# Three VectorE calls and one TensorE call stand elsewhere in the turn of a six-layer local-attention kernel

## The chip, the cores and the metric

The kernel runs on 1 core of a Trainium2 chip. The metric is the device time of one execution in microseconds. Engines are named as the profile names them: PE is TensorE's matmul, PEld its weight load, DVE is VectorE, ACT is ScalarE, POOL is GpSimd, SP is SyncE with its DMA queue.

## The reference

The program computes two blocks. In each, a normed input goes through two branches, and both are added to it. The change lies in one branch of the first block, a stack of six layers on 16 sequences of 256 tokens and 128 channels:

```python
for i in range(DEPTH):                     # 6
    x = attn_layer(shift_tokens(x), Wqkv[i], q_scale[i], k_scale[i], Wo[i]) + x
    x = ffn_layer(shift_tokens(x), ln_g[i], ln_b[i], W1[i], b1[i], W2[i], b2[i]) + x

def attn_layer(x, Wqkv, qs, ksc, Wo):      # 16 heads of 64
    q, k, v = split(x @ Wqkv)
    q = l2norm(q) * qs;  k = l2norm(k) * ksc
    q = q * cos * scale + rotate_half(q) * sin * scale
    k = k * cos / scale + rotate_half(k) * sin / scale
    sim = q . k * 8 over the own and the previous window of 32, masked
    return (softmax(sim) @ v) @ Wo

def ffn_layer(x, g, bln, W1, b1, W2, b2):
    xn = (x - mean) / sqrt(var + 1e-5) * g + bln
    a, gate = split(xn @ W1 + b1)
    return (a * gelu(gate)) @ W2 + b2
```

Around it stand a branch of attention with random Fourier features (before it in the program) and the second block, linear attention and a mixture of eight experts (after it). The diff does not touch them.

## The kernel before

The program has three phases one after the other, and the change is in the second, `layers_phase`. The residual stream of all 16 sequences stays in SBUF (`XF`, named `stream` in rows). One sequence in one layer is a batch, and there are 6 x 16 = 96 of them. Every engine has a written order of calls, its `turn`, and runs it 100 times: a turn works on several batches at once, each at another stage. In a turn, `n1` is the batch whose q, k and v are projected (written `now` for the last piece of v), `gs` and `ga` are quarter batches (groups) whose scores and whose attention output are computed, `e` is the batch in which the output projection is added to the stream, and `h` is the batch in its feed-forward part. A turn has four blocks, one for each group.

Each call waits on semaphores for the exact step of the other engine that it needs, and an engine runs its calls strictly in the written order. So a call that waits holds up everything written behind it on that engine.

The calls that matter here, with their lines:

- DVE `cosines` (L738) and `sines` (L748) multiply a projected tile in PSUM by the rotary tables. When both have read the tile `PJ[0]` for piece 0, PE may overwrite it: `v1` (PE, L221 to L223, projection of v for `now`) waits for that count, `rot >= following.n * 8 + 2`.
- DVE `sum_squares` (L756) reduces the squares that ACT has made of the same tile. Its results are read in `newton`, in the fourth block.
- DVE `row_max` (L762) reads scores, and PE `shift` (L312) waits for it; DVE `row_sum` (L768, L770) and `norm_out` (L778) finish the softmax of a group.
- DVE `add_residual` (L832, L833, L835) reads the output projection of `e` out of the PSUM tile `X` (`ps_tail`) and adds it to the stream. PE `rstd_rows(h, e)` (L382) writes the row scale of batch `h` into the same tile, and so waits for that read: `pe.wait_ge(resid1, projected.n + 1)`.
- DVE `normalize(h)` (L849) needs `rstd_rows`, ACT `scale_bias` (L574) needs `normalize`, and PE `hidden01(h, n1)` (L388) needs that, and the cosines and sines of piece 1 as well, since it writes their PSUM tile.
- PE `score` (L295 the mask, L304 the products), `pv` (L333), `q_t` (L277), `k_t` (L286), `out_t` (L342), `probs_t` (L321) and `q1` (L221 to L223) are the group's matmuls and the next projection of q.

Of the kernel before, what the change touches and what calls it, by code (L numbers as in the profile page):

```python
# [43 lines left out]
def after(eng, sem, count):  # L44

    if not isinstance(count, int) or count > 0:
        eng.wait_ge(sem, count)
# [19 lines left out]
def layers_phase(nc, layer_qk, layer_w, consts, XF):  # L67

    ctx = ExitStack()
    with ctx:  # L70
# [142 lines left out]
        def _(pe):  # L213
# [94 lines left out]
            def shift(g):  # L308

                if g.live:  # L310
                    pe.wait_ge(nmax, g.n + 1)
                    mm(S[:].rearrange("p (a e) -> p a e", e=DH), IDR[:], NMX[:].unsqueeze(2).broadcast_to((P, 8, DH)), start=False, stop=True,  # L312
                       skip_group_check=True).then_inc(shifted, 1)

            def probs_t(g):

                if g.live:
                    pe.wait_ge(exped, g.n + 1)
                    after(pe, ot_out, g.n)
                    for c in range(4):  # L320
                        last = nc.tensor.transpose(A[:, c * P:(c + 1) * P], E[:, g.k % 2, c * P:(c + 1) * P], IDENT[:])  # L321
                    last.then_inc(pt_mm, 1)

            def pv(g):

                if not g.live:
                    return
                pe.wait_ge(pt_out, g.n + 1)
                pe.wait_ge(v2_in, g.m.n * V2DMA + (V2TILE0 if g.t == 0 else V2DMA))
                for c in range(4):  # L330
                    for w in range(4):
                        o = c * P
                        last = mm(A[WIN * w:WIN * w + WIN, o:o + P], PT[:, o + WIN * w:o + WIN * w + WIN],  # L333
                                  V2[:, 4 * g.t + w, :, 4 * g.half + c, :], start=True, stop=True)
                last.then_inc(pv_mm, 1)
# [40 lines left out]
            def rstd_rows(m, projected):  # L376

                if m.live:
                    pe.wait_ge(diag, m.n + 1)
                    if projected.live:  # L380
                        pe.wait_ge(resid1, projected.n + 1)
                    mm(X[:, 0:N], MEAN[:], DG[:].rearrange("p a b -> p (a b)"), start=True, stop=True).then_inc(bc_mm, 1)  # L382
# [34 lines left out]
            def turn(layer, j):  # L417
                now, n1, n2 = Batch(layer, j), Batch(layer, j + 1), Batch(layer, j + 2)
                w, e, h = Batch(layer, j - 1), Batch(layer, j - 2), Batch(layer, j - 3)
                gt, gs, ga = ([Group(layer, j, s - d) for s in range(4)] for d in (1, 2, 3))  # L420

                score(gs[0])
                pv(ga[0])
                q_t(gt[0])
                shift(gs[0])
                if j == B - 1 and more(layer):
                    pe.wait_ge(split, layer * 6 + 10)
                k0(n1)
                out_t(ga[0])
                k_t(gt[0])  # L430
                v1(now, n1)
                probs_t(gs[0])

                score(gs[1])
                pv(ga[1])
                q_t(gt[1])
                shift(gs[1])
                rstd_rows(h, e)
                q1(n1)
                mean(e)  # L440
                out_t(ga[1])
                k_t(gt[1])
                if j == 3 and (not isinstance(layer, int) or layer > 0):
                    pe.wait_ge(w_in, layer * 16 + 16)
                hidden01(h, n1)
                probs_t(gs[1])
                variance(e)

                score(gs[2])
                pv(ga[2])  # L450
                q_t(gt[2])
                shift(gs[2])
                hidden2(h, e)
                out_t(ga[2])
                k_t(gt[2])
                k1(n1, h)
                mix(h)
                probs_t(gs[2])
                if j == B - 1 and more(layer):
                    pe.wait_ge(split, layer * 6 + 12)  # L460
                v0(n1)

                score(gs[3])
                pv(ga[3])
                q_t(gt[3])
                shift(gs[3])
                if j == B + 1 and more(layer):
                    pe.wait_ge(wo_in, layer * 16 + 32)
                wo_first(w)
                out_t(ga[3])  # L470
                k_t(gt[3])
                if j == B - 2 and more(layer):
                    pe.wait_ge(split, layer * 6 + 8)
                q0(n2)
                probs_t(gs[3])
                wo_second(w)
# [217 lines left out]
        def _(dve):  # L694
# [35 lines left out]
            def cosines(m, i):  # L730

                if not m.live:
                    return
                t, x, b = QK_PIECES[i]
                dve.wait_ge(squared, m.n * 4 + i + 1)
                after(dve, tk_mm if x else tq_mm, m.n * 4 - 6 + 2 * t)
                cos = CS[:, t, x, 0, :].unsqueeze(1).broadcast_to((P, HEADS, DH))
                tt(U[m.p][:, t, x, :].rearrange("p (h e) -> p h e", e=DH), PJ[b][:].rearrange("p (h e) -> p h e", e=DH), cos,  # L738
                   ALU.mult).then_inc(rot, 1)
# [10 lines left out]
            def sum_squares(m, i):  # L750

                if m.live:
                    dve.wait_ge(squared, m.n * 4 + i + 1)
                    if i == 0:
                        after(dve, arg_qk, m.n)
                    nc.vector.reduce_sum(SS[:, 16 * i:16 * i + 16], SQ[:].rearrange("p (h e) -> p h e", e=DH), AX).then_inc(sumsq, 1)  # L756
# [7 lines left out]
            def row_sum(g):  # L764

                if g.live:
                    dve.wait_ge(exped, g.n + 1)
                    nc.vector.reduce_sum(SM[:], E[:, g.k % 2, :].rearrange("p (a e) -> p a e", e=DH), AX).then_inc(esum, 1)  # L768
                    dve.wait_ge(esum, g.n + 1)
                    nc.vector.reciprocal(RS[:], SM[:]).then_inc(rsum, 1)  # L770

            def norm_out(g):

                if g.live:
                    dve.wait_ge(pv_mm, g.n + 1)
                    after(dve, ot_mm, g.n)
                    dve.wait_ge(rsum, g.n + 1)
                    tt(O[:].rearrange("p (a e) -> p a e", e=DH), A[:].rearrange("p (a e) -> p a e", e=DH),  # L778
                       RS[:].unsqueeze(2).broadcast_to((P, 8, DH)), ALU.mult).then_inc(o_norm, 1)
# [84 lines left out]
            def turn(layer, j):  # L864
                n1, w, e, h = Batch(layer, j + 1), Batch(layer, j - 1), Batch(layer, j - 2), Batch(layer, j - 3)
                gs, ga = ([Group(layer, j, s - d) for s in range(4)] for d in (2, 3))

                row_max(gs[0])
                norm_out(ga[0])
                cosines(n1, 0)  # L870
                sines(n1, 0)
                sum_squares(n1, 0)
                add_residual(e)
                row_sum(gs[0])

                sum_squares(n1, 1)
                row_max(gs[1])
                norm_out(ga[1])
                normalize(h)
                cosines(n1, 1)  # L880
                sines(n1, 1)
                center(e)
                row_sum(gs[1])
                variance_arg(e)
                if j == B - 1 and more(layer):
                    divide(layer + 1, 2, proj_v, layer * B * 2 + 2 * B)
                if j == B - 2 and more(layer):
                    divide(layer + 1, 0, proj_qk, layer * B * 4 + 4 * B - 1)

                sum_squares(n1, 2)  # L890
                row_max(gs[2])
                norm_out(ga[2])
                glu(h, 0)
                glu(h, 1)
                cosines(n1, 2)
                glu(h, 2)
                sines(n1, 2)
                row_sum(gs[2])

                finish(h)  # L900
                sum_squares(n1, 3)
                row_max(gs[3])
                norm_out(ga[3])
                newton(n1, e)
                cosines(n1, 3)
                sines(n1, 3)
                rstd_diag(e, n1)
                row_sum(gs[3])
                if j == B - 2 and more(layer):
                    divide(layer + 1, 1, proj_qk, layer * B * 4 + 4 * B)  # L910
                    tables(layer + 1)
# [1193 lines left out]
```

## Time and profile before

| | |
|---|---|
| time, median of 3 runs | 4691.14 us (4690.97 to 4697.8) |
| the profiled execution's own time | 4690.97 us |
| its span | 4689.2 us |
| PE busy | 4405.3 us (94%) |
| PEld busy | 3464.9 us (74%) |
| DVE busy | 3646.9 us (78%) |
| ACT busy | 3019.9 us (64%) |
| POOL busy | 1787.4 us (38%) |
| mean granted TensorE clock | 0.967 |

The span runs from the first to the last instruction, and the execution's own time is 1.8 us more. Shares are over all three phases. The layers phase runs from about 570 us to about 4050 us of the span, and its turns repeat every 34.9 us, but for those in which the weights of the next layer are taken over. One turn in the middle, read row by row, stands for nearly all of them.

### The profile page before, as it was taken

The page shows a single profiled execution, that of the slowest core. Times are in us where ns is not written, and L with a number is a line of the kernel's source. Part 1 is how long each engine was busy: PE and PEld are TensorE (multiplying, and loading weights), DVE is VectorE, ACT ScalarE, POOL GpSimd, SP SyncE. Part 2 cuts the span into 40 slices and gives each one's busy share as a digit, 9 for nine tenths or more (in the row PEclk, how much of TensorE's full clock was granted, in tenths as well). Part 3 has the DMA queues.
Part 4 walks back from the last instruction along what each step waited for, and adds up shares of the span by engine and source line. Part 5 has one row for each costly group of instructions (what it writes and reads, how often), then busy time and mean ns, then how long its engine had stood idle before and what let it go on. Part 6 is the DMA issues. An engine that isn't in the chain of part 4 may idle for free. (4 is left out here: it accounts for less than half of the span.)

```text
span 4689.2 us, 118293 instructions
## 1 busy us (share of the span) xinstructions
PE 4405.3 (94%) x45408; PEld 3464.9 (74%) x45408; DVE 3646.9 (78%) x6437; ACT 3019.9 (64%) x4718; POOL 1787.4 (38%) x966
## 2 busy tenths in 40 slices
PE   6999689999999999999999999999999999689999
PEld 2333268887888878888788887888878888478878
DVE  6877588888888888888888888888888888466554
ACT  5777457776777766776677676767767776233333
POOL 0000155554455545555455554555545555000000
PEclk9998799999999999999999999999999999789999
DMA  0000122222322222222222222222222222100000
GB/s 29 6 5 5 48 60 60 54 60 52 82 56 60 61 54 76 60 61 53 72 64 61 54 58 71 67 54 58 61 71 65 53 60 60 55 8 7 7 7 5
DMA packets 132797, 229.65 MB, mean 49 GB/s; under 512 B 29080, under 2 KB 33824, under 8 KB 131104
## 3 DMA queue, kind: packets, MB, share of 16 engines
q1 hardware_dynamic: 132256, 222.28, 18.2%
q8 instruction: 359, 5.88, 0.5%
q14 instruction: 182, 1.49, 0.1%
HBM read 29.23 MB, written 4.19 MB: 7 GB/s over the span
## 5 line engine op out<-in xcount | busy, mean ns | idle before, releaser
L660 POOL TENSOR_TENSOR qk_rotated<-qk_rotated,rotary_sines 128x1024 f32<-128x1024 f32 x384 | 922.8, 2403 | 1615.6 <-DVE rotary_sines L748 1615.6
L671 POOL TENSOR_TENSOR qk_rotated<-qk_rotated,rnorm 128x1024 f32<-128x1024 f32 x384 | 732.6, 1908 | 7.4
L509 ACT ACTIVATE q_t<-ps_qk_t 128x512 f32<-128x512 f32 x384 | 229.4, 597 | 568.9 <-PE ps_qk_t L277 568.9
L756 DVE TENSOR_REDUCE qk_sumsq<-qk_squared 128x16 f32<-128x1024 f32 x384 | 464.8, 1210 | 140.0 <-ACT qk_squared L502 140.0
L221 PE MATMUL ps_proj<-qkv_w_hi,x_shifted_hi 128*128 128x512 f32 x1152 | 510.7, 443 | 40.1 <-DVE qkv_w_lo L716 24.0
L738 DVE TENSOR_TENSOR qk_rotated<-ps_proj,rotary_scaled 128x1024 f32<-128x1024 f32 x384 | 467.7, 1218 | 7.6 <-ACT qk_squared L502 4.4
L748 DVE TENSOR_TENSOR rotary_sines<-ps_proj,rotary_scaled 128x1024 f32<-128x1024 f32 x384 | 466.5, 1215 | 1.7 <-POOL qk_rotated L660 1.7
L523 ACT ACTIVATE k_t_by_head<-ps_qk_t 64x512 f32<-64x512 f32 x768 | 452.0, 589 | 11.5 <-PE ps_qk_t L286 2.0
L223 PE MATMUL ps_proj<-qkv_w_hi,x_shifted_lo 128*128 128x512 f32 x1152 | 458.2, 398 | 0.0
L222 PE MATMUL ps_proj<-qkv_w_lo,x_shifted_hi 128*128 128x512 f32 x1152 | 456.4, 396 | 0.0
L554 ACT ACTIVATE attn_out_t<-ps_attention 128x512 f32<-128x512 f32 x384 | 228.9, 596 | 304.9 <-PE ps_attention L342 304.9
L502 ACT ACTIVATE qk_squared<-ps_proj 128x1024 f32<-128x1024 f32 x384 | 393.6, 1025 | 46.6 <-PE ps_proj L223 15.9
L304 PE MATMUL ps_scores<-k_t_by_head,q_t 128*32 128x128 f32 x12288 | 415.9, 276 | 1.8 <-ACT k_t_by_head L523 1.6
L333 PE MATMUL ps_attention<-v_by_window,probs_t 128*32 128x128 f32 x12288 | 406.3, 273 | 0.9 <-ACT probs_t L547 0.9
L304 PEld LDWEIGHTS ps_scores<-k_t_by_head,q_t 128*32 128x32 f32 x12288 | 312.6, 110 | 115.7 <-issue 115.5
L1801 ACT ACTIVATE e_hidden<-e_ps_hidden,e_b_in 128x512 f32<-128x512 f32 x256 | 175.1, 687 | 337.2 <-PE e_ps_hidden L1756 337.0
L333 PEld LDWEIGHTS ps_attention<-v_by_window,probs_t 128*32 128x32 f32 x12288 | 343.0, 110 | 2.3 <-ACT probs_t L547 1.7
L762 DVE TENSOR_REDUCE neg_max<-ps_scores 128x8 fp32r<-128x512 f32 x384 | 264.4, 688 | 97.7 <-PE ps_scores L304 91.7
L778 DVE TENSOR_TENSOR attn_out<-ps_attention,row_rsum 128x512 f32<-128x512 f32 x384 | 264.4, 689 | 51.9 <-PE ps_attention L333 51.9
L221 PEld LDWEIGHTS ps_proj<-qkv_w_hi,x_shifted_hi 128*128 128x128 f32 x1152 | 220.3, 191 | 94.3 <-DVE rotary_sines L748 37.4
L1745 PEld LDWEIGHTS e_ps_expert<-e_w_out,e_hidden 128*128 128x128 f32 x2048 | 263.6, 191 | 20.0 <-ACT e_hidden L1801 0.3
L1745 PE MATMUL e_ps_expert<-e_w_out,e_hidden 128*128 128x128 f32 x2048 | 265.8, 275 | 0.0
(248 smaller groups left out, 9592.7 us busy)
## 6 DMA issues: line engine op xcount, KB each, us to landing
v_by_window<-v_tokens SPq DMA_DIRECT2D x1152, 128.0 KB, 2.4
v_by_window<-v_tokens SPq DMA_DIRECT2D x384, 64.0 KB, 2.0
v_by_window<-v_by_window SPq DMA_DIRECT2D x192, 64.0 KB, 2.0
qkv_w_raw<-in_layer_qk_dram SPq DMA_DIRECT2D x7, 1664.0 KB, 7.7
layer_w<-in_layer_w_dram SPq DMA_DIRECT2D x6, 580.5 KB, 3.8
layer_w<-in_layer_w_dram SPq DMA_DIRECT2D x6, 512.0 KB, 3.5
f_x<-in_x_dram SPq DMA_DIRECT2D x8, 256.0 KB, 5.6
x_attn<-f_y SPq DMA_DIRECT2D x8, 256.0 KB, 2.0
```

The source lines that it names most:

```text
L221: mm(out, hi, HI[:, o:o + 512], start=True, stop=False)
L222: mm(out, hi, LO[:, o:o + 512], start=False, stop=False)
L223: last = mm(out, lo, HI[:, o:o + 512], start=False, stop=True)
L304: last = mm(S[WIN * w:WIN * w + WIN, c * P:(c + 1) * P], QT[:, 4 * g.half + c, q:q + WIN], KD[:, :, 4 * g.half + c, k:k + 2 * WIN], start= ...
L333: last = mm(A[WIN * w:WIN * w + WIN, o:o + P], PT[:, o + WIN * w:o + WIN * w + WIN], V2[:, 4 * g.t + w, :, 4 * g.half + c, :], start=True, ...
L523: a(KD[r, h, 4 * g.half:4 * g.half + 4, base:base + P], TP[r, :].rearrange("p (c k) -> p c k", k=P), ACT.Copy).then_inc(kt_out, 1)
L660: tt(u, u, TB[:], ALU.add).then_inc(added, 1)
L671: tt(u, u, r.unsqueeze(3).broadcast_to((P, 2, 8, DH)), ALU.mult).then_inc(scaled, 1)
L738: tt(U[m.p][:, t, x, :].rearrange("p (h e) -> p h e", e=DH), PJ[b][:].rearrange("p (h e) -> p h e", e=DH), cos, ALU.mult).then_inc(rot, 1)
L748: tt(TB[:].rearrange("p (h a b) -> p h a b", a=2, b=DH // 2), swapped(b), sin, ALU.mult).then_inc(rot, 1)
L756: nc.vector.reduce_sum(SS[:, 16 * i:16 * i + 16], SQ[:].rearrange("p (h e) -> p h e", e=DH), AX).then_inc(sumsq, 1)
L1745: last = mm(YB[e % 2][:, chunk(c)], H[:, e % 2, m, chunk(c)], WO[:, e, m, :], start=(m == 0), stop=(m == HM - 1))
```

## The change

Both edits change only the place of a call within a turn. Nothing is computed in another way, and no wait is added or taken out of a call.

```diff
@@ turn of PE
                 k_t(gt[0])
                 v1(now, n1)
                 probs_t(gs[0])
+                rstd_rows(h, e)
 
                 score(gs[1])
                 pv(ga[1])
                 q_t(gt[1])
                 shift(gs[1])
-                rstd_rows(h, e)
                 q1(n1)
                 mean(e)
                 out_t(ga[1])
@@ turn of DVE
 
                 row_max(gs[0])
                 norm_out(ga[0])
+                sum_squares(n1, 0)
                 cosines(n1, 0)
                 sines(n1, 0)
-                sum_squares(n1, 0)
+                row_sum(gs[0])
                 add_residual(e)
-                row_sum(gs[0])
 
                 sum_squares(n1, 1)
                 row_max(gs[1])
```

On DVE, from the norm of the first group's output to the row maximum of the second group's scores, the order of one turn was this:

```order
L778 TENSOR_TENSOR attn_out<-ps_attention,row_rsum 128x512
L735 ISA
L47 REGISTER_ALU
L738 TENSOR_TENSOR qk_rotated<-ps_proj,rotary_scaled 128x1024
L748 TENSOR_TENSOR rotary_sines<-ps_proj,rotary_scaled 128x1024
L756 TENSOR_REDUCE qk_sumsq<-qk_squared 128x16
L832 TENSOR_TENSOR y_shifted<-stream,ps_tail 64x256
L833 TENSOR_TENSOR y_shifted<-stream,ps_tail 64x255
L834 ISA
L835 TENSOR_TENSOR stream<-stream,ps_tail 128x256
L768 TENSOR_REDUCE row_sum<-probs 128x8
L770 RECIPROCAL row_rsum<-row_sum 128x8
```

The same stretch of the changed kernel's DVE order:

```order
L778 TENSOR_TENSOR attn_out<-ps_attention,row_rsum 128x512
L753 ISA
L756 TENSOR_REDUCE qk_sumsq<-qk_squared 128x16
L47 REGISTER_ALU
L738 TENSOR_TENSOR qk_rotated<-ps_proj,rotary_scaled 128x1024
L748 TENSOR_TENSOR rotary_sines<-ps_proj,rotary_scaled 128x1024
L768 TENSOR_REDUCE row_sum<-probs 128x8
L770 RECIPROCAL row_rsum<-row_sum 128x8
L832 TENSOR_TENSOR y_shifted<-stream,ps_tail 64x256
L833 TENSOR_TENSOR y_shifted<-stream,ps_tail 64x255
L834 ISA
L835 TENSOR_TENSOR stream<-stream,ps_tail 128x256
```

The reduction of squares went ahead of the two rotary products, and the row sum with its reciprocal went ahead of the three residual sums.

On PE, from the probabilities' transposes to the next projection, the order before and then the changed one:

```order
L321 MATMUL ps_attention<-ident,probs 128x128 x4
L295 MATMUL ps_scores<-mask,ident_r 128x512
L298 REGISTER_ALU
L300 REGISTER_ALU
L304 MATMUL ps_scores<-k_t_by_head,q_t 32x128 x16
L329 REGISTER_ALU
L333 MATMUL ps_attention<-v_by_window,probs_t 32x128 x16
L273 ISA
L47 REGISTER_ALU
L277 MATMUL ps_qk_t<-ident,qk_rotated 128x128 x4
L312 MATMUL ps_scores<-neg_max,ident_r 128x512
L382 MATMUL ps_tail<-rstd_diag,mean_sel 128x256
```

The changed kernel, from the same transposes on:

```order
L321 MATMUL ps_attention<-ident,probs 128x128 x4
L382 MATMUL ps_tail<-rstd_diag,mean_sel 128x256
L295 MATMUL ps_scores<-mask,ident_r 128x512
L298 REGISTER_ALU
L300 REGISTER_ALU
L304 MATMUL ps_scores<-k_t_by_head,q_t 32x128 x16
L329 REGISTER_ALU
L333 MATMUL ps_attention<-v_by_window,probs_t 32x128 x16
L273 ISA
L47 REGISTER_ALU
L277 MATMUL ps_qk_t<-ident,qk_rotated 128x128 x4
L312 MATMUL ps_scores<-neg_max,ident_r 128x512
```

The row-scale matmul stands ahead of the whole second block of scores, where it stood behind it.

## Rows read from the trace of the kernel before

**Rows 1.** Windows: stretch; its length; busy and count of PE, PEld, DVE, ACT, POOL; clock; DMA.

```profile
2004.36:2039.27 34.91, 34.70 (x407) 29.03 (x406) 29.23 (x51) 25.16 (x42) 18.46 (x11) 1.00 0.22 56
```

**Rows 2.** Timeline of PE: start, length, engine, line, operation, idle before and releaser.

```profile
2014.64 1.06 PE L333 MATMUL ps_attention<-v_by_window,probs_t 128*32 128x128 f32 x32
...
2018.05 0.47 PEld L286 LDWEIGHTS ps_qk_t<-ident,qk_rotated 128*128 128x128 f32 x4
...
2018.78 0.19 PEld L221 LDWEIGHTS ps_proj<-qkv_w_hi,x_shifted_hi 128*128 128x128 f32 x1 [0.26 <-DVE rotary_sines L748]
...
2020.59 0.19 PEld L295 LDWEIGHTS ps_scores<-mask,ident_r 128*128 128x128 f32 x1
...
2021.03 1.08 PE L304 MATMUL ps_scores<-k_t_by_head,q_t 128*32 128x128 f32 x32
...
2021.93 1.06 PE L333 MATMUL ps_attention<-v_by_window,probs_t 128*32 128x128 f32 x32
...
2023.68 0.19 PEld L312 LDWEIGHTS ps_scores<-neg_max,ident_r 128*128 128x128 f32 x1 [0.34 <-DVE neg_max L762]
2023.79 0.41 PEld L382 LDWEIGHTS ps_tail<-rstd_diag,mean_sel 128*128 128x128 f32 x2
2024.22 0.19 PEld L221 LDWEIGHTS ps_proj<-qkv_w_hi,x_shifted_hi 128*128 128x128 f32 x1
...
2027.37 1.59 PEld L388 LDWEIGHTS ps_proj<-y_normed,layer_w 128*128 128x128 f32 x8 [0.32 <-DVE rotary_sines L748]
```

**Rows 3.** Timeline of DVE in the same turn.

```profile
2015.77 0.69 DVE L778 TENSOR_TENSOR attn_out<-ps_attention,row_rsum 128x512 f32<-128x512 f32 x1 [0.18 <-PE ps_attention L333]
2016.38 1.21 DVE L738 TENSOR_TENSOR qk_rotated<-ps_proj,rotary_scaled 128x1024 f32<-128x1024 f32 x1
2017.51 1.22 DVE L748 TENSOR_TENSOR rotary_sines<-ps_proj,rotary_scaled 128x1024 f32<-128x1024 f32 x1
2018.64 1.21 DVE L756 TENSOR_REDUCE qk_sumsq<-qk_squared 128x16 f32<-128x1024 f32 x1
2019.76 0.40 DVE L832 TENSOR_TENSOR y_shifted<-stream,ps_tail 64x256 f32<-64x256 f32 x1
...
2020.66 0.42 DVE L835 TENSOR_TENSOR stream<-stream,ps_tail 128x256 f32<-128x256 f32 x1
2021.00 0.68 DVE L768 TENSOR_REDUCE row_sum<-probs 128x8 f32<-128x512 f32 x1
...
2021.83 1.20 DVE L756 TENSOR_REDUCE qk_sumsq<-qk_squared 128x16 f32<-128x1024 f32 x1
2022.94 0.68 DVE L762 TENSOR_REDUCE neg_max<-ps_scores 128x8 fp32r<-128x512 f32 x1
2023.54 0.68 DVE L778 TENSOR_TENSOR attn_out<-ps_attention,row_rsum 128x512 f32<-128x512 f32 x1
2024.63 0.42 DVE L849 TENSOR_TENSOR y_normed<-y_centered,ps_tail 128x256 f32<-128x256 f32 x1 [0.41 <-PE ps_tail L382]
...
2026.11 1.22 DVE L748 TENSOR_TENSOR rotary_sines<-ps_proj,rotary_scaled 128x1024 f32<-128x1024 f32 x1
```

**Rows 4.** Waits from 1500 to 3500 us: who waited for whom, total, times, longest.

```profile
PEld ps_proj L388 <- DVE rotary_sines L748: 18.2, 55, 0.3
PEld ps_proj L221 <- DVE rotary_sines L748: 13.9, 52, 0.4
```

**Rows 5.** Timeline, all engines: the squares that PE's variance matmul reads, and that matmul.

```profile
2028.64 0.42 ACT L568 ACTIVATE rstd_diag<-y_centered 128x256 f32<-128x256 f32 x1
...
2029.54 0.53 PEld L373 LDWEIGHTS ps_tail<-mean_sel,rstd_diag 128*128 128x128 f32 x4
```

**Rows 6.** Windows around idle stretches of PE, columns as in rows 1.

```profile
4190.00:4192.44 2.44, 1.02 (x5) 0.81 (x6) 1.86 (x6) 0.57 (x1) 0.00 (x0) 1.00 0.08 24
4192.44:4196.50 4.06, 4.06 (x13) 2.71 (x12) 0.00 (x0) 0.00 (x0) 0.00 (x0) 0.50 0.17 50
...
610.00:615.00 5.00, 2.71 (x43) 1.93 (x42) 2.25 (x3) 4.40 (x7) 4.20 (x2) 1.00 0.61 147
```

## The prediction

> **What bounds the kernel now.** I read the page first: PE is busy 94% of the span and nothing else is above 78%. Then the windows view over one turn of the layers phase: of 34.91 us PE is busy 34.70, DVE 29.23, ACT 25.16, at a granted clock of 1.00 [rows 1]. So in a turn PE has nearly no idle time, and what makes PE wait longer makes the turn longer, unless a later wait of PE shrinks by as much. Then the timeline of that turn, to see where PE waits at all and for whom. Three waits for another engine stand there [rows 2]: 0.26 us before v1 (L221, at 2018.78), which ends with the sines at 2017.51 + 1.22 = 2018.73 [rows 3]; 0.34 us before the shift (L312, at 2023.68), for the row maximum; 0.32 us before hidden01 (L388, at 2027.37), for the sines of piece 1, which end at 2027.33 [rows 3]. All three are for DVE. DVE in turn has no idle time from 2016.38 to the end of its second norm_out at 2024.22 and then waits 0.41 us for rstd_rows [rows 3]. So in the first half of a turn the two engines run as a pair, with DVE slightly late. Last, the table of waits from 1500 to 3500 us shows how regular this is: the wait before hidden01 came 55 times, that before v1 52 times, in some 56 turns (2000 us at 34.9 us, a few turns being longer) [rows 4].
>
> **The change part by part.** No instruction is added or removed, so the sum holds only waits. I replay the turn with its own durations. Successive DVE instructions overlap by some 0.1 us, and I take the pitch from start to start: sum of squares 1.12 (2018.64 to 2019.76), a rotary product 1.13 (2016.38 to 2017.51), row sum with reciprocal 0.83 (2021.00 to 2021.83) [rows 3]. PE starts 0.05 us after the DVE result it waits for (2018.73 to 2018.78) [rows 2, 3].
>
> *Sum of squares ahead of cosines and sines.* It starts at 2016.38 in their place; its squares were made in the turn before. Cosines then start at 2017.50, sines at 2018.63, and end at 2019.85 instead of 2018.73: 1.12 us later. PE's v1 can start no earlier than 2019.90, against 2018.78. Nothing hides this, since v1 was already waiting: +1.12 us. Behind v1 in PE's order stand probs_t, rstd_rows and all of the second block. POOL also gets the sines 1.12 us later, but its busy time is 18.46 of 34.91 us [rows 1], which covers that.
>
> *Row sum ahead of the residual.* Row sum starts at 2019.76, add_residual at 2019.76 + 0.83 = 2020.59, and its last sum, which ends 1.32 us after the start of the first (2019.76 to 2020.66 + 0.42), at 2021.91 instead of 2021.08 [rows 3]. The sum of squares behind starts where it did, at 2021.83. In the old order nobody waited for the residual.
>
> *rstd_rows ahead of the second scores.* Now PE waits for the residual in a place where it did not. From v1 to the scores' first load PE takes 1.81 us (2018.78 to 2020.59) [rows 2], so PE arrives at 2019.90 + 1.81 = 2021.71, and the residual lets it go at 2021.96: +0.25. rstd_rows itself holds the load port 0.43 us (2023.79 to 2024.22) [rows 2], which is now paid ahead of the scores and saved behind the shift. The scores start 1.12 + 0.25 + 0.43 = 1.80 us late.
>
> *What is late next.* The products end at 2022.11 + 1.80 = 2023.91 [rows 2]; DVE, done with its reduction at 2023.03, waits about 0.9 us, and gives the row maximum at about 2024.66. PE reaches the shift at 2023.68 - 0.34 + 1.80 = 2025.14, so its 0.34 us wait is gone. q1 follows 0.11 us after the shift (2023.68 to 2023.79) [rows 2], at 2025.25 instead of 2024.22: +1.03, which is 1.12 + 0.25 - 0.34. DVE's second norm_out needs pv, which ends at 2022.99 + 1.80 = 2024.79 [rows 2]; by the first group it starts 0.07 later (2015.70 to 2015.77) [rows 2, 3], at 2024.86 instead of 2023.54: +1.32. But rstd_rows has long been done, so the 0.41 us wait goes and normalize starts 0.6 us after norm_out (2022.94 to 2023.54 is the pitch of a like instruction) [rows 3], at 2025.47 instead of 2024.63: +0.84. The sines of piece 1 come 1.48 us behind (2024.63 to 2026.11) and end at 2028.17 [rows 3]. PE is ready for hidden01 at 2027.37 - 0.32 + 1.03 = 2028.08 and must wait until 2028.22, against 2027.37: **+0.85 us**. From there on both engines are 0.85 us late. ACT is up to 1.03 late; the tightest place that I find is its squares for the variance, done at 2029.06 while PE loads at 2029.54 [rows 5]: 0.48 us of slack against 0.18 of extra lateness. So nothing is added, and since PE has no other idle time to give back, nothing is returned.
>
> *The bounds.* If the residual came just in time (the 0.25 vanished), norm_out and all behind it would be 0.25 earlier: 0.60 a turn. If DVE did not catch up by its 0.41, PE's own chain would hold: 1.03, the wait before hidden01 growing no further. I take 0.85, the direct replay.
>
> *How many turns.* Of 96 turns with a residual, three at the end have no next projection. In five, where a next layer's weights are split, v1 does not wait for the sines (in the window of rows 4 these are four, 52 waits in some 56 turns); PE is 1.1 us or more behind there, which covers the 1.12, and I charge 0.1. Two early turns have no residual yet: 0.8 each. Sum: 88 x 0.85 + 5 x 0.1 + 2 x 0.8 = 76.9 us. Against the profiled execution's own 4690.97 us that is 4767.9, **4768 us**; the median of the runs shown, 4691.14, differs from it by 0.2. With 0.60 and 1.03 a turn it is 4746 and 4784.
>
> **The clock.** PE's idle time ahead of v1, by its load row, grows from 0.26 to 1.38 us (from the end of k_t's loads at 2018.52 to 2019.90) [rows 2]. The trace has both cases near this. Between 4190.00 and 4192.44 PE was busy 1.02 of 2.44 us, idle 1.42, and the granted clock then stood at 0.50, the 1.2 GHz level, for 4.06 us; between 610 and 615 us it was idle 2.29 of 5.00, in two pieces, and the clock stayed at 1.00, the 2.4 GHz level [rows 6]. My 1.38 us once in a turn, the first part of it filled by k_t's last matmuls, is nearer to the latter, where one piece is about 1.15. The Trainium skill (TensorE: Matmul & The Clock Gate, Part 1) says that the throttled state is the default and that activity releases it, which speaks against any change that lets PE idle; by that rule alone a fall in each turn is possible.
>
> **The rivals.**
> (a) *The clock falls too.* One fall costs about half of 4.06 us, 2.0 us [rows 6]. In each of 88 turns: 4768 + 178 = 4946 us; in one of four: 4812. For it: the first pair of rows 6. Against it: the third.
> (b) *Nothing is given back.* The two later waits stay as they are, because the row maximum and the sines slip by as much as PE: 1.12 + 0.25 = 1.37 a turn, 4690.97 + 121 = 4812 us. Against it: DVE's 0.41 us of waiting must go, as rstd_rows is early.
> (c) *The delay is absorbed.* Some later part of the turn has slack that PE's rows don't show, or v1 starts when it did: 4691 us. Against it: 34.70 of 34.91 [rows 1].
> (d) *Faster.* The mechanism is the early rstd_rows: it takes away the waits of 0.34 and 0.32 us on PE, 0.66 x 88 = 58 us, 4633 us. It decides if the sines and the residual reach PE as early as now, so if DVE could do the sum of squares in idle time ahead of the cosines. It has 0.18 us there, before norm_out [rows 3], where 1.12 is wanted, and that idle time lies before a call that precedes the sum of squares anyway.
>
> **How the numbers follow.** Forecast 0.80, (a) 0.08, (b) 0.05, (c) 0.04, (d) 0.03. The range takes the forecast's bounds, 4746 to 4784, and a little above for a few falls of the clock: 4746 to 4790. Within 0.2% (9 us, about what a measurement of this kernel can tell from no change) is (c), faster is (d), slower is the rest: 0.03, 0.04, 0.93.
>
> **What would show it.** In the changed kernel's trace v1 waits about 1.4 us for the sines by the load row where it waited 0.26; rstd_rows' load waits some 0.2 to 0.3 us for L835; the row maximum waits 0.9 us for the scores; L312 and L849 wait for nothing; L388's wait is 0.1 to 0.2 us. An ordinary turn takes 35.76 us instead of 34.91, at clock 1.00. I am wrong if the turn is as long as before, if PE's later waits for DVE are as long as before, or if clock values under 1.00 appear in ordinary turns.

## The result, and the profile after

The changed kernel takes 4773.38 us (median of 4 runs, 4767.69 to 4774.09) against 4691.06 us (median of 4 runs of the kernel before): ratio 1.0173, 95% interval 1.0157 to 1.0188. It is slower, by about 82 us by the medians and by some 76 us by the two profiled executions (4767.12 us, which is not one of those four, against 4690.97 us).

The page of the changed kernel, first its span and part 1 (engine, busy time, share of the span, instructions):

```profile
span 4765.3 us, 118293 instructions
...
PE 4401.0 (92%) x45408; PEld 3464.7 (73%) x45408; DVE 3667.8 (77%) x6437; ACT 3012.5 (63%) x4718; POOL 1787.7 (38%) x966
```

The same instructions are there, and PE is no busier; the span grew by idle time. The windows view over one ordinary turn (columns as in [rows 1]):

```profile
2032.50:2068.23 35.73, 34.56 (x408) 28.96 (x407) 29.48 (x51) 25.09 (x42) 18.48 (x11) 1.00 0.23 58
```

A turn went from 34.91 to 35.73 us, at the same granted clock of 1.00. PE's busy time stayed (34.70 and 34.56 us), so its idle time in a turn rose from 0.2 to 1.2 us. Where it lies, the timeline shows, PE's load rows first and then DVE's:

```profile
2048.93 0.19 PEld L221 LDWEIGHTS ps_proj<-qkv_w_hi,x_shifted_hi 128*128 128x128 f32 x1 [1.38 <-DVE rotary_sines L748]
...
2051.01 0.30 PEld L382 LDWEIGHTS ps_tail<-rstd_diag,mean_sel 128*128 128x128 f32 x2 [0.23 <-issue]
2051.34 0.19 PEld L295 LDWEIGHTS ps_scores<-mask,ident_r 128*128 128x128 f32 x1
...
2054.15 0.19 PEld L312 LDWEIGHTS ps_scores<-neg_max,ident_r 128*128 128x128 f32 x1
...
2057.24 1.59 PEld L388 LDWEIGHTS ps_proj<-y_normed,layer_w 128*128 128x128 f32 x8 [0.16 <-DVE rotary_sines L748]
```

```profile
2045.40 1.21 DVE L756 TENSOR_REDUCE qk_sumsq<-qk_squared 128x16 f32<-128x1024 f32 x1
2046.53 1.22 DVE L738 TENSOR_TENSOR qk_rotated<-ps_proj,rotary_scaled 128x1024 f32<-128x1024 f32 x1
2047.66 1.22 DVE L748 TENSOR_TENSOR rotary_sines<-ps_proj,rotary_scaled 128x1024 f32<-128x1024 f32 x1
...
2050.48 0.42 DVE L835 TENSOR_TENSOR stream<-stream,ps_tail 128x256 f32<-128x256 f32 x1
...
2053.02 0.69 DVE L762 TENSOR_REDUCE neg_max<-ps_scores 128x8 fp32r<-128x512 f32 x1 [1.00 <-PE ps_scores L304]
...
2054.51 0.41 DVE L849 TENSOR_TENSOR y_normed<-y_centered,ps_tail 128x256 f32<-128x256 f32 x1
```

Set beside [rows 2, 3]: v1 (L221) waits 1.38 us where it waited 0.26, and starts 0.05 us after the sines end (2047.66 + 1.22 = 2048.88). L382 waits 0.23 us, for the residual: L835 ends at 2050.90 and L382 starts 0.11 us later; the bracket names only "issue" there, but no other input of it is that late. L312 and L849 have lost their waits of 0.34 and 0.41 us, L388's fell from 0.32 to 0.16, and the row maximum now waits 1.00 us for the scores.

### The profile page after: what moved, and what is told of

It is laid out like the page before. It is cut to its first block and busy times, and to the rows that moved or that the text cites. A ratio compares the mean times of both kernels' runs of the same rounds, so it can differ in the third digit from the quotient of the medians.

```text
span 4765.3 us, 118293 instructions
## 1 busy us (share of the span) xinstructions
PE 4401.0 (92%) x45408; PEld 3464.7 (73%) x45408; DVE 3667.8 (77%) x6437; ACT 3012.5 (63%) x4718; POOL 1787.7 (38%) x966
## 5 line engine op out<-in xcount | busy, mean ns | idle before, releaser
L671 POOL TENSOR_TENSOR qk_rotated<-qk_rotated,rnorm 128x1024 f32<-128x1024 f32 x384 | 732.9, 1909 | 7.4
L221 PE MATMUL ps_proj<-qkv_w_hi,x_shifted_hi 128*128 128x512 f32 x1152 | 494.3, 429 | 136.5 <-DVE rotary_sines L748 110.9
L221 PEld LDWEIGHTS ps_proj<-qkv_w_hi,x_shifted_hi 128*128 128x128 f32 x1152 | 220.9, 192 | 187.7 <-DVE rotary_sines L748 134.7
L547 ACT ACTIVATE probs_t<-ps_attention 128x512 f32<-128x512 f32 x384 | 227.6, 593 | 85.6 <-PE ps_attention L321 85.4
```

Of the source, the lines that this page charges most:

```text
L221: mm(out, hi, HI[:, o:o + 512], start=True, stop=False)
L671: tt(u, u, r.unsqueeze(3).broadcast_to((P, 2, 8, DH)), ALU.mult).then_inc(scaled, 1)
```

## The experiments

There are three edits in the change: the early L382 on PE (call it P), the sum of squares ahead of the rotary products (S), and the row sum ahead of the residual (R). The diff is P + S + R. Five runs took parts of it, to see whether the loss is the sum of its parts; R alone was not run. Ratios are against runs of the kernel before on the same chip; "turn" is the length of an ordinary turn in the trace.

**P alone.**

```diff
                 probs_t(gs[0])
+                rstd_rows(h, e)
 ...
                 shift(gs[1])
-                rstd_rows(h, e)
```

> Only the row-scale matmul (L382) moves ahead of the second scores; DVE keeps its old order. Two theories. Theory 1, two gates: PE is held by two DVE results, the sines before v1 and, once L382 stands ahead of the scores, the residual (L835); the later of the two on PE's clock decides. Here the residual still ends at 2021.08 of the read turn and PE arrives at 2020.59: L382 waits about 0.5 us, the scores start 0.97 late, but the waits before L312 (0.34), L849 (0.41) and L388 (0.32) swallow it: the turn becomes 0.0 to 0.05 us longer, 4691 to 4695 us. Theory 2, sines alone: the whole loss comes from the sum of squares ahead of the sines, and the early L382 brings what it takes off the later waits: the turn gets 0.3 to 0.6 us shorter, 4640 to 4665 us.

4692.63 us, ratio 0.9995 (0.9985 to 1.0005), turn 34.95 us, as theory 1 has it. L382 waits 0.55 us for the residual, and the later waits swallow it:

```profile
1770.13 0.30 PEld L382 LDWEIGHTS ps_tail<-rstd_diag,mean_sel 128*128 128x128 f32 x2 [0.55 <-issue]
...
1773.26 0.19 PEld L312 LDWEIGHTS ps_scores<-neg_max,ident_r 128*128 128x128 f32 x1
```

**S alone.**

```diff
+                sum_squares(n1, 0)
                 cosines(n1, 0)
                 sines(n1, 0)
-                sum_squares(n1, 0)
```

> Only the sum of squares of piece 0 moves ahead of cosines and sines on DVE; L382 and the row sum stay. Theory 1, two gates: v1 starts 1.12 us late, the wait before L312 (0.34) goes, L382 is 0.78 late, L849 keeps its wait of 0.41: the turn is 0.79 us longer, 4690.97 + 88 x 0.79 + 2 = 4762 us. Theory 2, sines alone: this edit is the whole loss, 0.83 to 0.85 a turn, 4766 to 4773 us. The two lie close; the trace tells them apart by L849's wait (0.41 by theory 1).

4760.3 us, ratio 1.0137 (1.0121 to 1.0154), turn 35.65 us (+0.74). That is near theory 1's 0.79 and below the 0.83 to 0.85 of theory 2, but the times alone would not tell the two apart. L849 keeps a wait, of 0.51 us, as theory 1 asks:

```profile
1801.05 0.42 DVE L849 TENSOR_TENSOR y_normed<-y_centered,ps_tail 128x256 f32<-128x256 f32 x1 [0.51 <-PE ps_tail L382]
```

**P + R,** the sines as early as ever:

```diff
+                row_sum(gs[0])
                 add_residual(e)
-                row_sum(gs[0])
```

> The row sum goes ahead of the residual and L382 ahead of the second scores, but the sum of squares stays behind the sines, so the sines reach v1 as early as before. Theory 1, two gates: the residual ends at 2021.91 as in the changed kernel, since the same DVE work stands ahead of it; PE arrives at 2020.59 and waits 1.37 us; the scores start 1.80 late and the turn is 0.83 to 0.85 us longer, as in the changed kernel: 4765 to 4773 us. Theory 2, sines alone: the sines are not late, so there is no loss: 4685 to 4695 us.

4767.56 us, ratio 1.0149 (1.0132 to 1.0166), turn 35.73 us. This is the run that decides. Its timeline at the same place, PE then DVE:

```profile
1801.27 0.19 PEld L221 LDWEIGHTS ps_proj<-qkv_w_hi,x_shifted_hi 128*128 128x128 f32 x1 [0.26 <-DVE rotary_sines L748]
...
1804.47 0.30 PEld L382 LDWEIGHTS ps_tail<-rstd_diag,mean_sel 128*128 128x128 f32 x2 [1.34 <-issue]
...
1803.94 0.42 DVE L835 TENSOR_TENSOR stream<-stream,ps_tail 128x256 f32<-128x256 f32 x1
```

v1 waits 0.26 us, as in the kernel before. All the idle time has moved to L382, 1.34 us, until L835 has ended at 1804.36. That it is the residual which ends this wait, the source view of L382 says for its matmuls (whole trace: us in total, times):

```profile
  DVE stream L835: 101.9, 90
```

And the turn is as long as in the changed kernel to the hundredth; the ratios, 1.0149 and 1.0173, have intervals that just overlap. So with P and R in, the place of the sum of squares costs nothing in an ordinary turn: the residual alone sets it.

**P + S,** the residual in its old place:

> The sum of squares goes ahead of the sines and L382 ahead of the second scores, but the residual keeps its place ahead of the row sum and ends at 2021.08. Theory 1, two gates: PE arrives at L382 at 2021.71, after the residual, so there is no wait there; the scores start 1.12 + 0.43 = 1.55 late, the turn is 0.60 us longer: 4690.97 + 88 x 0.60 + 2 = 4746 us. Theory 2, sines alone: v1 is as late as in the changed kernel, so the loss is the same: 4766 to 4773 us.

4746.57 us, ratio 1.0103 (1.0086 to 1.012), turn 35.49 us (+0.58). v1 waits 1.38 us and L382 for nothing:

```profile
1794.17 0.19 PEld L221 LDWEIGHTS ps_proj<-qkv_w_hi,x_shifted_hi 128*128 128x128 f32 x1 [1.38 <-DVE rotary_sines L748]
...
1796.01 0.30 PEld L382 LDWEIGHTS ps_tail<-rstd_diag,mean_sel 128*128 128x128 f32 x2
```

With S in and R out, P gains: 35.49 against 35.65 us for S alone. Without S it gains nothing. And R, put to these two, costs 0.24 us a turn (35.73 us for all three).

**S + R,** without P:

> Both DVE edits, with L382 left behind the shift. Theory 1, two gates: the residual ends at 2021.91 but nobody is near it, since L382 comes only at 2024.5; what is left is the late v1, so the turn is as long as with the sum of squares alone, 35.65 us (+0.74), about 4760 us, and the row sum's place costs nothing. Theory 3: a late residual costs by itself, whatever stands behind it: 35.73 us or more, 4767 us.

4755.57 us, ratio 1.0126 (1.0109 to 1.0143), turn 35.66 us, as with S alone. Beside S, R costs nothing as long as nobody waits for the residual; theory 3 falls.

Turn lengths together: before 34.91, P 34.95, S 35.65, S + R 35.66, P + S 35.49, P + R 35.73, all three 35.73 us.

**A way out: squares at the end of the turn before.** DVE idles 0.79 us there, ahead of the first row maximum. In the kernel before:

```profile
2014.90 0.69 DVE L762 TENSOR_REDUCE neg_max<-ps_scores 128x8 fp32r<-128x512 f32 x1 [0.79 <-PE ps_scores L304]
```

In the diff `n2` is the batch behind `n1`; the first batch's reduction stands ahead of the first turn.

```diff
                 sines(n1, 0)
-                sum_squares(n1, 0)
                 add_residual(e)
 ...
                 row_sum(gs[3])
+                sum_squares(n2, 0)
```

> The kernel before, but the sum of squares of piece 0 stands at the end of the turn before (behind row_sum(gs[3])), where DVE waits 0.79 us for scores. Theory 1: the row maximum of the first group starts 0.23 late, which no one waits for; the sines end as before, the residual 1.12 us earlier, the second sum of squares waits for ACT (2021.11), the second row maximum is ready in time, so L312's wait of 0.34 goes and the rest follows: 0.34 us a turn less, 4691 - 30 = 4661 us. Rival: the first row maximum is on the path, so the turn gets up to 0.23 longer: 4711 us.

4674.69 us, ratio 0.9956 (0.9943 to 0.997), turn 34.57 us (-0.34 as expected). The time fell by some 22 us and not 30: in each layer three turns stayed at about 34.93 us, and of the turns in which the next layer's weights are split some gained less and some got longer. Why is open.

**The same with P.**

> The same, with L382 ahead of the second scores. Theory 1: the residual now ends at 2019.96, before PE arrives at 2020.59, so the early L382 waits for nothing and takes away L849's wait of 0.41 as well; the sines of piece 1 end 0.52 us earlier than in the kernel before and PE is ready 0.34 earlier + waits 0.14: the turn gets 0.50 us shorter, 4691 - 44 = 4647 us. Rival, L382 ahead of the scores is never worth anything: as the kernel without it, 4661 us, or 0.1 us a turn longer.

4672.76 us, ratio 0.9952 (0.9939 to 0.9965), turn 34.59 us. A miss: 4647 was expected. The gain of the early L382 was there (L849 and L312 wait for nothing) but v1 started 0.22 us later than in the kernel before, for the sines (5.79 against 5.57 us after the load of the mask of the scores ahead of it, medians). DVE was late at the turn's head, and it had no idle time left there. The row that differs is L793, the first step of the rsqrt chain, which takes 0.67 us here and about 0.50 us in the kernel before. The source view of that line in four kernels, from 1500 to 3500 us (before, after, this one, and the next), with shortest, median and longest in ns:

```profile
L793 DVE TENSOR_TENSOR rsqrt_arg<-qk_sumsq,tiny x56: 215/500/535, 1504.1 to 3480.0; 128x64 f32<-128x64 f32 x56
```

```profile
L793 DVE TENSOR_TENSOR rsqrt_arg<-qk_sumsq,tiny x54: 215/674/694, 1521.0 to 3462.8; 128x64 f32<-128x64 f32 x54
```

```profile
L793 DVE TENSOR_TENSOR rsqrt_arg<-qk_sumsq,tiny x56: 215/668/704, 1529.2 to 3493.4; 128x64 f32<-128x64 f32 x56
```

```profile
L793 DVE TENSOR_TENSOR rsqrt_arg<-qk_sumsq,tiny x55: 214/215/215, 1510.4 to 3478.5; 128x64 f32<-128x64 f32 x55
```

In the changed kernel's timeline it stands beside a product of POOL:

```profile
2070.76 1.90 POOL L671 TENSOR_TENSOR qk_rotated<-qk_rotated,rnorm 128x1024 f32<-128x1024 f32 x1
...
2072.07 0.67 DVE L793 TENSOR_TENSOR rsqrt_arg<-qk_sumsq,tiny 128x64 f32<-128x64 f32 x1
```

POOL ends at 2072.66 and L793 at 2072.74. In every trace an L793 that overlaps a product of POOL ends 0.08 us behind it, whenever it starts.

**POOL's product out of the way.** On the kernel before:

```diff
                 scale(now, 2)
+                scale(now, 3)
                 add_terms(n1, 2)
                 low_part(n2, (added, n1.n * 4 + 3))
-                scale(now, 3)
```

> The kernel before, but POOL multiplies the fourth piece by the norms (scale(now, 3), L671) ahead of add_terms(n1, 2), in POOL's idle time, not behind low_part. In all traces so far the first step of the rsqrt chain on DVE (L793) ends 0.08 us after that L671, and takes 0.50 or 0.67 us where its shortest is 0.215. Theory 4: the two engines get in each other's way there. Then L793 takes about 0.22 us here. PE waits for nothing at that place, and DVE's 0.79 us of waiting at the turn's head grows to about 1.05, so the time stays: 4685 to 4700 us. Rival: L793 is slow by itself, 0.5 us here as well.

L793 takes 0.215 us in 55 of 55 (the fourth row above), so POOL's product did hold it up, and the ordinary turn stays at 34.91 us. But the time is 4720.41 us, ratio 1.0051 (1.0033 to 1.0068), outside what I expected: a miss. The loss lies in the two turns of each layer in which DVE splits the next layer's weights: in most layers 44.7 and 42.8 us long where they were 41.8 and 39.9, which over five pairs is nearly all of the 28 us. There POOL's products now meet another DVE instruction on SBUF, L716:

```profile
1672.40 4.21 POOL L671 TENSOR_TENSOR qk_rotated<-qk_rotated,rnorm 128x1024 f32<-128x1024 f32 x2
1673.08 1.78 DVE L714 CAST qkv_w_hi<-qkv_w_raw 128x1024 fp32r<-128x1024 f32 x1
1674.89 2.80 DVE L716 TENSOR_TENSOR qkv_w_lo<-qkv_w_raw,qkv_w_hi 128x1024 fp32r<-128x1024 f32 x1
```

L716 ends at 1677.69, 1.08 us behind POOL. The source view of L716 from 700 to 3900 us, in the kernel before and in this one:

```profile
L716 DVE TENSOR_TENSOR qkv_w_lo<-qkv_w_raw,qkv_w_hi x15: 1224/1225/2806, 1092.7 to 3431.0; 128x1024 fp32r<-128x1024 f32 x15
```

```profile
L716 DVE TENSOR_TENSOR qkv_w_lo<-qkv_w_raw,qkv_w_hi x15: 2803/2805/2807, 1094.6 to 3461.6; 128x1024 fp32r<-128x1024 f32 x15
```

**The same move on the kernel of e7.**

> The kernel of e7 with the same move on POOL. In e7 DVE had no idle time at the turn's head, and the sines came to v1 0.22 us late; I ascribe that to L793 being held by POOL's L671 (0.67 us). Theory 4: with L671 out of the way L793 takes 0.22 us, DVE is 0.45 us earlier at the head, v1 starts about 0.27 us earlier than in e7, and the turn takes 34.33 us (34.60 in e7): 4672 - 23 = 4649 us. Rival: e7's late sines come from the 0.33 us that the moved reduction does not find in the 0.79 us gap, whatever L793 does: 34.55 to 34.60 us, 4668 to 4674 us.

4672.49 us, ratio 0.9953 (0.9939 to 0.9967): in time a miss again, for 4649 was expected. The turn is 34.37 us, as theory 4 has it, and v1 is back at its old place; but the time did not move, since the five pairs of split turns ate the gain (86.6 us in the first pair, 82.4 in e7).

**POOL's old order in those two turns.** The kernel of e9; the diff is against POOL's order in the kernel before.

```diff
                 scale(now, 2)
+                dividing = j in (B - 2, B - 1)
+                if not dividing:
+                    scale(now, 3)
                 add_terms(n1, 2)
                 low_part(n2, (added, n1.n * 4 + 3))
-                scale(now, 3)
+                if dividing:
+                    scale(now, 3)
```

> The kernel of e9, but in the two turns of a layer in which DVE splits the next layer's weights (L714, L716) POOL keeps its old order. In e9 all fifteen L716 took 2.80 us, in e7 most took 1.23, and the five pairs of such turns took some 86.6 us against 81 to 82.4 us in e7. Theory 4, POOL's SBUF work and DVE's SBUF work hold each other up: L716 is back to 1.23 in most cases, the pairs of turns are as short as in e7, the ordinary turns stay at 34.37 us, and the time is 4672 - 5 x 4.8 = 4648 us. Rival: the long split turns of e9 have another cause (the order of turns around them), and the time stays at 4668 to 4674 us.

4648.47 us (4 runs, 4647.52 to 4649.91), ratio 0.9904 (0.9887 to 0.992): faster than both kernels, by 1% and 2.6%. The split's second step (L720 in this kernel) is back to a median of 1.22 us, with 5 of 15 still at 2.80 as in the kernel before, and ordinary turns stay at 34.36 us. So this clash is shown from both sides: in all traces L793 and the split's second step are long when one of POOL's sums or products runs beside them, and only then. How much of this kernel's gain is the early L382's is not shown, as no run takes P alone out of it.

## Why the prediction was right, and where its reasoning was not

**Total.** 4768 us was forecast, in a range of 4746 to 4790; measured were 4773.38 (median) and 4767.12 (the profiled execution). The terms of the sum, as measured: v1's wait 0.26 to 1.38 us, forecast 1.38; L382's wait 0.23, forecast 0.25; L312 and L849 without a wait, as forecast; L388's wait 0.16, forecast 0.14; the row maximum's 1.00, forecast 0.9; an ordinary turn 35.73, forecast 35.76. That the sum meets the profiled execution within 1 us is luck in part: the ordinary turns lost 0.82 us each and not 0.85, some 2.6 us less over 88 turns, and falls of the clock, which the sum left out, added some 4 us (below). Three of the four timed runs lie near 4773.5; there is no trace of them, and where their 6 us come from stays open.

**The step that failed: what the 1.12 us are due to.** PE's lateness was written as 1.12 (late sines) + 0.25 (late residual) - 0.34, as if each edit added its part, and of the sum of squares it said "nothing hides this". The runs show otherwise. PE meets two gates one after the other, the sines before v1 and the residual before L382, and the later one sets the time. In the changed kernel that is the residual, which ends at the same point of DVE's order with the sum of squares ahead of the sines or behind them. P + R, with no late sines at all, gives the same 35.73 us. The total came out right because the replay took the maximum of the two arrivals at L382, but its words put the loss on an edit that, beside the other two, costs nothing in an ordinary turn. Alone it does cost, 0.74 us a turn.

**A smaller miss of the same kind: the duration of L382.** I took 0.43 us from its load to the next. In its new place it is 0.33 (2051.01 to 2051.34), and the products follow the mask 0.53 us later (0.44 before): the two cancel.

**ACT's lateness.** I named the squares for the variance as the tightest place and found enough slack. A tighter one was missed: the gates. The table of waits of the changed kernel from 1500 to 3500 us:

```profile
PEld ps_proj L221 <- DVE rotary_sines L748: 69.6, 50, 1.5
...
DVE gate L855 <- ACT gate L583: 8.5, 47, 0.2
PEld ps_proj L388 <- DVE rotary_sines L748: 7.5, 49, 0.2
```

DVE waits 0.18 us for ACT's gate in 47 turns, where it did in 2 in the kernel before, and so its third sines, and POOL behind them, are 0.18 us late. In the changed kernel DVE's idle time at the turn's head takes it up. In e7 it did not: the sines, POOL's chain, L793 and the next turn's head lie behind each other. This wait goes with P: in the five traces with the early L382 and POOL's old order it came 47 to 51 times and L793 took 0.67 us (medians of 0.67 to 0.68), in the four without P 1 to 4 times and L793 took 0.48 to 0.50. That the gate wait is what adds the 0.17 us to L793 is argued from this; no run takes that wait away by itself.

**The rivals.** (b), nothing given back, and (c), absorbed, are out by the waits above: of PE's later waits 0.34 and 0.16 us came back, no more. (d), faster by the early L382, needed the sines and the residual no later than now, and that condition fits what came: with the sum of squares out of the way and POOL's product too, the fastest kernel here has the early L382 in it, though its own share was not measured there.

**(a), the clock.** In ordinary turns it stayed at 1.00 in spite of 1.38 us without a load, as the third of [rows 6] suggested. The Trainium skill (TensorE: Matmul & The Clock Gate, Part 1) has the throttled state as the default and activity as what releases it; in the ordinary turns of this trace no fall followed from that. The granted clock did fall elsewhere. At the loop's return to its start PE idles some 2 us or more in both kernels. There the clock stayed at 1.00 in three of four cases in the kernel before, and fell in all four in the changed one. One case of before, then one of after (columns as in [rows 1]; the windows start at different points of the idle stretch, so only the clocks compare):

```profile
1836.37:1843.88 7.51, 5.24 (x85) 4.43 (x84) 3.80 (x6) 1.28 (x3) 3.74 (x2) 1.00 0.17 38
```

```profile
1862.23:1870.01 7.78, 6.75 (x84) 5.54 (x83) 4.55 (x5) 2.49 (x5) 1.71 (x1) 0.78 0.27 68
```

The turns that hold these stretches took 37.6 to 37.9 us before in three of four cases and 39.7 to 39.9 after. That is some 4 us of the 76 beyond what an ordinary turn's 0.82 explains: a small part of rival (a) did happen, at a place that the prediction did not name, though its range left room for a few falls. Whether the edit causes it is open. Between runs of one kernel the mean clock differs too (0.962 to 0.968 among runs of the kernel before, with 4702.67 and 4686.74 us at the ends), so chance plays a part. But chance alone fits the traces poorly: at these four returns the clock fell four times in P + R and in P + S as well, and never in P, S or S + R. Each of these is one trace, and no run tests it.

## What to carry to other kernels

When calls are moved on two engines, list for each waiting instruction the point at which its input arrives and take the latest along the chain; don't add the delays of the edits, and test them in pairs, since one may hide wholly behind another. Moving a wait ahead of work that doesn't need it is harmless only if its input is there by then: the early row scale and the late residual together cost 0.82 us a turn, the early row scale alone 0.04, and beside the late sines, with the residual in its old place, it gave 0.16 us. And before work is moved into another engine's idle time, see which instructions of a third engine on SBUF will then run beside it, in the rare turns too.

## What the runs showed of the hardware

A DVE instruction that reads two SBUF tensors was held until POOL's SBUF product had ended, and the profile shows it as a longer instruction, not as idle time before it. L793 took 0.215 us alone and in most turns 0.50 or 0.67 beside L671, ending 0.08 us after it; the split's subtraction (L716) took 1.22 us alone and 2.80 beside it, ending 1.08 us after it. Either way what remains of the instruction when POOL ends is 0.14 us less than its whole length alone (0.215 - 0.08, 1.22 - 1.08: an estimate from these rows). The other side was held as well: the products of POOL that started while DVE cast the weights (L714) took 2.34 to 2.37 us, where others took 1.89 to 1.93.

The Trainium skill states such a thing (SBUF — State Buffer, "SBUF: two separate sides"): VectorE and GpSimd share a port pair as an exclusive lock for the length of an instruction, with two SBUF inputs on VectorE's side. The traces agree for L793 and L716. DVE's rotary products, which read one operand from PSUM, took 1.20 to 1.23 us throughout.
